# Four residual layers on eight cores: bias parts in two rows, shared fills, high parts first, a shorter gate, another order of steps

**Profiler page.** How to read it: one execution, slowest core, us unless ns; L and a number is a source line. 1 busy time by engine, 2 the same in 40 slices (tenths; PEclk the granted TensorE clock), 3 DMA queues, 4 the chain that set the end, 5 groups by cost and what they waited for, 6 DMA issues and landing times. The chain is left out here.

```text
span 180.3 us, 2833 instructions; the slowest of 8 cores (175.7 to 180.3 us)
## 1 busy us (share of the span) xinstructions
PE 155.1 (86%) x972; PEld 123.2 (68%) x972; DVE 116.6 (65%) x251; ACT 107.4 (60%) x221; POOL 104.9 (58%) x108
## 2 busy tenths in 40 slices
PE   6467998689799998777799599999999999999980
PEld 5254786577576875574568477887888888778760
DVE  2199377979989999999655856731104128476684
ACT  2381889999999999672238563161486425614320
POOL 8855799900506697552037879420979955945411
PEclk9988699999999999999999999999999999999998
DMA  4983633420300437092102435403156653000002
GB/s 126 263 252 123 233 116 112 140 106 0 115 5 0 155 140 230 16 327 68 62 4 81 154 116 196 153 4 116 54 179 191 210 185 116 2 0 0 4 6 110
DMA packets 6354, 20.14 MB, mean 112 GB/s; under 512 B 706, under 2 KB 1090, under 8 KB 6340
## 3 DMA queue, kind: packets, MB, share of 16 engines
q1 hardware_dynamic: 6340, 19.96, 33.9%
HBM read 19.43 MB, written 0.52 MB: 111 GB/s over the span
## 5 line engine op out<-in xcount | busy, mean ns | idle before, releaser
L397 POOL TENSOR_TENSOR weights_hi_lo<-weights_raw,weights_hi_lo 128x512 fp32r<-128x512 f32 x65 | 82.0, 1288 | 38.3 <-ACT weights_hi_lo L451 38.3
L312 PE MATMUL bank<-weights_hi_lo,xT_hi_lo 128*128 128x512 f32 (+1 forms) x336 | 77.0, 369 | 6.7 <-DVE weights_hi_lo L583 4.4
L312 PEld LDWEIGHTS bank<-weights_hi_lo,xT_hi_lo 128*128 128x128 f32 x336 | 56.4, 195 | 18.9 <-ACT xT_hi_lo L455 2.6
L451 ACT ACTIVATE weights_hi_lo<-weights_raw 128x512 fp32r<-128x512 f32 x69 | 40.8, 631 | 15.6 <-PE bank L925 7.5
L499 ACT ACTIVATE probs<-bank,minus_max 128x128 f32<-128x128 f32 (+1 forms) x64 | 22.5, 463 | 0.3 <-DVE minus_max L645 0.3
L932 PE MATMUL bank<-weights_hi_lo,hT_hi_lo 128*128 128x512 f32 x72 | 19.8, 400 | 0.0
L533 ACT ACTIVATE hT_hi_lo<-bank 128x512 fp32r<-128x512 f32 (+2 forms) x12 | 6.5, 542 | 20.9 <-PE bank L320 19.8
L390 POOL TENSOR_TENSOR back_rstd<-back_mean_var,minus_half 128x1 f32<-128x1 f32 x8 | 4.4, 548 | 25.0 <-DVE back_mean_var L589 24.7
L925 PE MATMUL bank<-weights_hi_lo,hT_hi_lo 128*128 128x512 f32 (+1 forms) x66 | 17.8, 402 | 0.0
L645 DVE TENSOR_REDUCE minus_max<-bank 128x2 f32<-128x512 f32 (+1 forms) x24 | 16.3, 683 | 1.3 <-PE bank L862 1.1
L733 DVE TENSOR_TENSOR hT_hi_lo<-bank,hT_hi_lo 128x512 fp32r<-128x512 f32 (+3 forms) x14 | 8.2, 592 | 12.8 <-ACT hT_hi_lo L533 12.3
(11 more groups left out here) (113 smaller groups left out, 210.3 us busy)
## 6 DMA issues: line engine op xcount, KB each, us to landing
weights_raw<-w SPq DMA_DIRECT2D x33, 512.0 KB, 3.5
weights_raw<-w SPq DMA_DIRECT2D x3, 256.0 KB, 6.5
x<-x SPq DMA_DIRECT2D x2, 256.0 KB, 5.1
late_rows<-rows SPq DMA_DIRECT2D x1, 512.0 KB, 3.8
out<-x SPq DMA_DIRECT2D x2, 256.0 KB, 2.0
constants_f<-cf SPq DMA_DIRECT2D x1, 147.0 KB, 2.9
constants_bf<-cb SPq DMA_DIRECT2D x1, 64.0 KB, 7.9
local_point<-rows SPq DMA_DIRECT2D x1, 64.0 KB, 4.4
```

The lines of the kernel that those rows point to most:

```text
L312: ins = pe.matmul(bank, xT[t][:, a, k * P:(k + 1) * P], weight(name, k, b, per_pair), start=n == 0 and x == 0, stop=final and n == 3 and x ...
L397: pool.tensor_tensor(lo, full, hi.bitcast(F32), ALU.subtract).then_inc(w_lo, 1)
L451: act.activation(hi, full, ACT.Copy).then_inc(w_hi, 1)
```

**Starting point.**

| | before |
|---|---|
| time, median of 3 runs | 182.39 us (182.18 to 182.72) |
| time of the profiled execution | 182.05 us |
| its span on the slowest core (the other cores from 175.7 us) | 180.3 us |
| TensorE matmuls busy | 155.1 us (86%) |
| VectorE busy | 116.6 us (65%) |
| ScalarE busy | 107.4 us (60%) |
| GpSimd busy | 104.9 us (58%) |
| DMA | 20.14 MB, mean 112 GB/s |

**Task.**

```python
def layer0_attn(h):                    # per core: one of 8 sequences, 256 x 512
    qkv = (h @ w_qkv.T + b_qkv).reshape(S, 8, 6, 16)      # 8 groups: 4 q, 1 k, 1 v
    q, k = rope(q), rope(k)                               # 32 heads of 16
    p = softmax(causal(q @ k.T / 16))
    return (p @ v) @ w_dense.T + b_dense

def layer0_ffn(x):
    top_vals, top_idx = top_k(x @ gate_W.T, 2)            # 28 experts
    gate_full = scatter(softmax(top_vals), top_idx)
    h = einsum('nd,erd->ner', x, lora_A) * (2 * gate_full)[:, :, None]
    return x @ base_W.T + einsum('ner,eor->no', h, lora_B)

def layer1_attn(x):                                       # powers 1..6 of x @ gate_w.T - local_point
    ...                                                   # + silu(x @ Wg.T) * (x @ Wu.T) @ Wd.T, 1248 wide
def layer1_ffn(x):
    x1, x2 = split(x @ w12.T + b12)
    return (silu(x1) * x2) @ w3.T + b3

for f in (layer0_attn, layer0_ffn, layer1_attn, layer1_ffn):
    x = x + layernorm(f(layernorm(x)))
```

**Patch.**

- The bias's raw row is read in two equal rows by one DMA; ScalarE multiplies by a column that is 0 in row 0 and 1 in row 1, and the subtraction of that from the raw rows then leaves the high part in row 0 and the low part in row 1: two rows in place of 33. The 33-row buffer and its fill are gone.
- The fills of ones, of the zero parts of q and k and of the ones beside v move from GpSimd to VectorE; the remaining ones stand first on GpSimd.
- The low parts of weight pair 2 move from GpSimd to VectorE (`FIRST_LO` 2 to 3).
- `kv` and `q` take all products with high weight parts of a half before those with low weight parts, and wait for each kind apart.
- The gate is built without a normalization of each weight; the division is done in the product with the experts.
- `ORDER` is another list (its first seven lines are shown of each).

```diff
--- before.py
+++ after.py
@@ -45,12 +45,11 @@
 HALF_PAIR = PAIR["fuse"] + 3
 RAW, RING = 4, 13
-FIRST_LO = 2
-BIAS_LO = 32
-BROWS = BIAS_LO + 1
+FIRST_LO = 3
+BROWS = 2
 BQ, BKV, BDENSE, BOUT = 0, QW, QW + 2 * KW, QW + 2 * KW + H
 NBIAS = BOUT + H
@@ -67,43 +66,43 @@
 ORDER = """
-warm.0 stats.0 norm.0 w.0 stats.1 warm.1 warm.2 xlo.0 warm.3 warm.4 warm.5 warm.6 warm.7 xhi.0 bias.0 warm.8
-warm.9 w.0.1 warm.10 warm.11 w.1 lntr.0 w.1.1 w.2 kv.0 w.2.1 norm.1 ropek.0 warm.12 warm.13 warm.14 rope.0 w.3
-evac.0 kv.0.1 xlo.1 xhi.1 kv.0.2 w.3.1 bias.0.1 warm.15 w.4 qlo.0 ropek.1 w.4.1 max.0 max.1 w.5 kv.0.3 kkeep.0
-warm.16 rope.1 qhi.0 warm.17 w.5.1 warm.18 q.0 max.2 orders.0 plo.0 max.3 lntr.1 qlo.1 w.6 max.4 evac.1 q.0.1
-q.0.2 qkeep.0 plo.1 q.0.3 qkeep.0.1 ktr.0 q.1 kv.1 w.6.1 kv.1.1 max.5 w.7 q.1.1 qkeep.0.2 warm.19 exp.0 exp.1
-plo.2 ctx.1 phi.0 kv.1.2 kv.1.3 kkeep.1 qtr.0 max.6 qhi.1 qtr.0.1 qtr.0.2 scores.0 plo.3 plo.4 q.1.2 max.7
-scores.1 exp.2 q.1.3 exp.3 probt.0 phi.1 ktr.1 qtr.0.3 phi.2 qkeep.0.3 exp.4 scores.2 phi.3 ctx.3 probt.1 exp.5
...
+stats.0 warm.0 warm.1 bias.0 warm.2 norm.0 warm.3 stats.1 warm.4 w.0 warm.5 warm.6 warm.7 w.0.1 xhi.0 norm.1
+xlo.0 w.1 w.1.1 warm.8 warm.9 w.2 w.2.1 warm.10 ropek.0 warm.11 evac.0 warm.12 warm.13 move.0 w.3 xhi.1 w.3.1
+w.4 warm.14 bias.0.1 w.4.1 lntr.0 warm.15 rope.0 w.5 qhi.0 warm.16 kv.0 kv.0.1 kkeep.0 evac.1 warm.17 xlo.1
+qkeep.0 qlo.0 qkeep.0.1 kv.0.2 lntr.1 kv.0.3 w.5.1 ropek.1 warm.18 warm.19 q.0 qkeep.0.2 q.0.1 max.0 qkeep.0.3
+max.1 q.0.2 exp.0 q.0.3 exp.1 phi.0 q.1 rope.1 kkeep.1 max.2 ktr.0 exp.2 plo.0 phi.1 exp.3 q.1.1 kv.1 max.3
+plo.1 kv.1.1 phi.2 max.4 kv.1.2 kv.1.3 q.1.2 qtr.0 qtr.0.1 qtr.0.2 ctx.1 qtr.0.3 plo.2 exp.4 scores.0 scores.1
+q.1.3 ktr.1 max.5 probt.0 scores.2 scores.3 plo.3 phi.3 probt.1 qlo.1 pv.0 max.6 qhi.1 phi.4 plo.4 exp.5 exp.6
...
 """
@@ -222,6 +222,7 @@
         k_tables, q_tables = tables(128), tables(192)
         iota = cf[:, 256:256 + NE]
         disc = cf[:, 288:288 + NORD]
+        second_row = cf[0:BROWS, 294:295]
         identb, mask = cb[:, 0:128], cb[:, 128:256]
@@ -257,6 +258,8 @@
         HALVES = (((0, 0, 0), (0, 0, 1), (1, 0, 0), (1, 0, 1)), ((2, 0, 0), (2, 0, 1), (3, 0, 0), (3, 0, 1)),
                   ((0, 1, 0), (1, 1, 0)), ((2, 1, 0), (3, 1, 0)))
+        HIGH_FIRST = (((0, 0, 0), (1, 0, 0), (2, 0, 0), (3, 0, 0)), ((0, 0, 1), (1, 0, 1), (2, 0, 1), (3, 0, 1)),
+                      *HALVES[2:])
         def halves(i, h):
@@ -301,12 +304,16 @@
             n = 2 * H // per_pair
             return ring[:, (PAIR[name] + k // per_pair) % RING, a, (k % per_pair) * n:(k % per_pair + 1) * n]
-        def product(pe, bank, t, name, n, lo_done, count, done, per_pair=2, final=True):
-            passes = HALVES[n]
+        def product(pe, bank, t, name, n, lo_done, count, done, per_pair=2, final=True, order=HALVES):
+            passes = order[n]
             for x, (k, a, b) in enumerate(passes):
-                if n < 2 and b == 0 and k % (per_pair // 2) == 0:
-                    split_wait(pe, PAIR[name] + k // per_pair, k % per_pair // (per_pair // 2))
+                if n < 2 and k % (per_pair // 2) == 0:
+                    pair, half = PAIR[name] + k // per_pair, k % per_pair // (per_pair // 2)
+                    if order is HIGH_FIRST and b == 0:
+                        pe.wait_ge(w_hi, halves(pair, half))
+                    elif order is HIGH_FIRST or b == 0:
+                        split_wait(pe, pair, half)
                 if n == 2 and x == 0 and lo_done is not None:
                     pe.wait_ge(lo_done[t], count)
                 ins = pe.matmul(bank, xT[t][:, a, k * P:(k + 1) * P], weight(name, k, b, per_pair),
@@ -339,11 +346,9 @@
             sp.dma_start(X[0][:, :], xr[0]).then_inc(s_x[0], 16)
             sp.dma_start(cf[:, :], cons_f).then_inc(s_cf, 16)
+            sp.dma_start(bias_raw[:, :], row_in[:, :]).then_inc(s_brow, 16)
             load(0)
             sp.dma_start(X[1][:, :], xr[1]).then_inc(s_x[1], 16)
-            sp.wait_ge(s_init, 1)
-            for at in (0, BIAS_LO):
-                sp.dma_start(bias_raw[at:at + 1, 0:NBIAS], row_in[:, :]).then_inc(s_brow, 16)
             load(1)
             load(2)
             sp.dma_start(cb[:, :], cons_b).then_inc(s_cb, 16)
@@ -364,26 +369,13 @@
         def _(pool):
             ch = Chain(pool, chain_pool)
             ch.link(pool.memset(mhalf[:, :], -0.5))
-            pool.memset(bias_raw[:, 0:NBIAS], 0.0).then_inc(s_init, 1)
-            def fill_first():
-                for h in range(2):
-                    ch.link(pool.memset(KTt[64 - 64 * h:128 - 64 * h, :, h, :].bitcast(F32), 0.0))
-            def fill_bias():
-                for parts in (bqkv, blate):
-                    pool.memset(parts[:, :].bitcast(F32), 0.0)
-                pool.memset(ones[:, :].bitcast(F32), 1.0).then_inc(s_init, 1)
-            def fill_parts():
-                pool.memset(qp[:, :, 3, :].bitcast(F32), 0.0)
-                for t in range(TILES):
-                    pool.memset(kp[t][:, :, 3, :].bitcast(F32), 0.0)
-                    ins = pool.memset(vp[t][:, :, :], 1.0)
-                ins.then_inc(s_init, 1)
+            for parts in (bqkv, blate):
+                ins = pool.memset(parts[:, :].bitcast(F32), 0.0)
+            ins.then_inc(s_init, 1)
+            pool.wait_ge(s_init, 1)
+            for h in range(2):
+                pool.memset(KTt[64 - 64 * h:128 - 64 * h, :, h, :].bitcast(F32), 0.0).then_inc(s_init, 1)
+                pool.wait_ge(s_init, h + 2)
             def rstd(t, n, var_done, mv, rs, done):
                 pool.wait_ge(var_done[t], n + 1)
@@ -407,7 +399,7 @@
                 part = lambda n: vp[t][:, :, n * HD:(n + 1) * HD]
                 full, rest = (b.rearrange("p (g d) -> p g d", d=HD) for b in (vf[t][:, :], vr[:, :]))
                 pool.wait_ge(kv_taken[t], 1)
-                pool.wait_ge(s_init, 3)
+                pool.wait_ge(s_ones, 1)
                 if t:
                     pool.wait_ge(vp_ready[0], 1)
                 ch.link(pool.tensor_copy(part(0), full))
@@ -421,7 +413,6 @@
                 pool.tensor_tensor(cfac[:, 1:NORD], disc[:, 0:NORD - 1], disc[:, 1:NORD],
                                    ALU.subtract).then_inc(cfac_diff, 1)
-            fill_first()
             orders()
             for step, i, n in STEPS:
                 if step == "w":
@@ -432,9 +423,6 @@
                     v_parts(i)
                 elif step == "stats" or step == "back" and n < 3:
                     rstd(i, 0 if step == "stats" else n + 1, fvar_done, mvf, rsf, frstd_done)
-                    if step == "stats" and i == 0:
-                        fill_bias()
-                        fill_parts()
                 elif step == "bstat":
                     rstd(i, n, bvar_done, mvb, rsb, brstd_done)
@@ -457,10 +445,10 @@
             def bias(n):
                 raw_row, parts = bias_parts(n)
-                low = slice(BIAS_LO, BROWS)
-                act.wait_ge(s_brow, 32)
-                act.wait_ge(s_init, 2)
-                act.activation(parts[low], raw_row[low], ACT.Copy).then_inc(bias_hi, 1)
+                act.wait_ge(s_brow, 16)
+                act.wait_ge(s_cf, 16)
+                act.wait_ge(s_init, 1)
+                act.activation(parts, raw_row, ACT.Identity, scale=second_row).then_inc(bias_hi, 1)
             def evac(t):
                 act.wait_ge(kv_done[t], 1)
@@ -475,7 +463,7 @@
             def kkeep(t):
                 act.wait_ge(ktr_done[t], 1)
-                act.wait_ge(s_init, 2)
+                act.wait_ge(s_init, 3)
                 for h in range(2):
                     rows = slice(64 * h, 64 * h + 64)
                     ins = act.activation(KTt[rows, :, h, t * P:(t + 1) * P],
@@ -484,9 +472,6 @@
             def qkeep(t, p):
                 act.wait_ge(qtr_done[t], p + 1)
-                if t == 0 and p == 0:
-                    act.wait_ge(bias_done, 2)
                 act.activation(QT[t][:, p, :], Qb[t][p][:, :], ACT.Copy).then_inc(qkept[t], 1)
             def exps(u):
@@ -575,6 +560,12 @@
         def _(dve):
             ch = Chain(dve, chain_dve)
             dve.memset(idle[:, :].bitcast(F32), 0.0).then_inc(warm_ready, 1)
+            dve.memset(ones[:, :].bitcast(F32), 1.0)
+            dve.memset(qp[:, :, 3, :].bitcast(F32), 0.0)
+            for t in range(TILES):
+                dve.memset(kp[t][:, :, 3, :].bitcast(F32), 0.0)
+                ins = dve.memset(vp[t][:, :, :], 1.0)
+            ins.then_inc(s_ones, 1)
             def w_rest(i, h):
                 if i < FIRST_LO:
@@ -706,22 +697,18 @@
                 dve.tensor_scalar(sm[:, 0:1], m8[t][:, 1:2], m8[t][:, 0:1], None,
                                   ALU.subtract).then_inc(diff_ready[t], 1)
                 ch.link(dve.max_index(i8[t][:, :], m8[t][:, :], lg))
-                dve.tensor_copy(idx[t][:, :], i8[t][:, 0:2])
```

(70 more changed lines are left out.)

12 lines of the change are left out of this document (1 added, 11 removed).

**Forecast.** Bounds: VectorE and ScalarE nearly full in attention, then TensorE full from about 110 us; gains come from reaching these earlier. 182.4 - 3.0 (start) - 0.3 (second tile's routing) = 179.1 us, range 176.5 to 182.0.

**Outcome.** The edit saved 2.9% of the run time.

| | before | after |
|---|---|---|
| time, median of 4 runs each | 182.56 us (182.18 to 183.55) | 177.38 us (176.96 to 178.00) |
| ratio, 95% interval | | 0.9711 (0.9661 to 0.9761) |
| time of the profiled execution | 182.05 us | 178.00 us |
| its span on the slowest core | 180.3 us | 176.2 us |
| VectorE busy | 116.6 us | 112.8 us |

What follows compares the result with a forecast made beforehand.

Steps and rivals of the forecast that it cites:

- 3.0 us off the first scores: Start of the kernel: first scores' product near 26 us in place of 28.91 us, 3.0 us net gained.
- The rival: Start, from the follow-up experiments: the order of VectorE's and ScalarE's queues set its length; no chance given.
- four things: Start: bias subtraction earlier, second normalization earlier, pair 2's parts off GpSimd, TensorE beginning on high parts; together 3.0 us net.
- the second tile's routing: Gate before the experts: two dependent steps fewer and one output moved give perhaps 1.0 us, of which 0.3 us counted.
- the first tile's routing: Gate of the first tile: claimed to be hidden, with no gain counted.
- the attention stage and TensorE's full stretch would only shift: Attention and the stretch from about 110 us: the change adds little to either; gains come from reaching them earlier.
- TensorE as full to the end: Last stage: from about 110 us TensorE is full, 19.97 of 20 us, and stays so to the end.
- The feared late weights: Dense stretch: late weight parts start TensorE's full stretch no sooner, 1.5 us new waits, 183.9 us; slower at chance 0.11.

**Why the time fell by 5.2 us, and where the prediction was right.**

The kernel went from 182.56 to 177.38 us (ratio 0.9711, interval 0.9661 to 0.9761). About 3.3 us come from the start, up to VectorE's first score maximum, where VectorE's subtractions no longer stand still beside GpSimd's. 1.9 us come from the shorter routing gate.

**The start.** The prediction took 3.0 us off the first scores, because VectorE's low parts of the weights (subtractions) were slowed by GpSimd's own subtractions. The direction held, and the size on the slowest core: in the two traces its first scores' product came at 26.73 in place of 28.91 us, and its way from the second tile's x to the first maximum fell from 19.8 to 16.7 us, 3.0 us, while x landed 0.8 us later in that execution. The cause is shown in kind: a subtraction of 0.68 us lasted 4.78 us beside three GpSimd subtractions before, and 0.69 us at most after; three subtractions put back on GpSimd, whose result nobody reads, made four parts last 5.03 instead of 2.50 us and that way 17.3 instead of 16.0 us on the middle one of the eight cores.

In size it is shown in part only. The added subtractions raised the time by just 0.7 us (178.05 us), because the device time is the slowest core's, and that core loses time to TensorE's clock as well. On cores where TensorE kept the higher of its two clocks (2.4 GHz) they cost 1.3 to 2.4 us: 17.3 us, against 15.3 to 16.0 us in the trace of the new kernel and 14.9 to 15.1 us in that with the old gate put back. The slowest core of the new kernel took 16.7 us without them, with TensorE's granted clock at 0.79 from 9 to 25 us. The gain at the start, with x's landing, was about 3.1 us on the slowest core and 2.3 us on the middle one, by the medians of 28 executions of the kernel before and four of the kernel after. That the slowest core gained just the 3.0 us of the prediction is partly luck: of the 2.3 us by which it lay over the middle core in the trace before, 1.4 us came with the long stretch and 0.9 us behind it, where TensorE ran at 1.2 GHz, a term that the prediction did not have.

The rival, that the second tile's normalization stood too late in the queues, fell for the device time: put back behind the low parts in the new kernel, it left the time at 177.45 us. It was not free on cores that kept 2.4 GHz, which took 15.9 to 16.2 us with it, against 15.3 to 16.0 us in the trace of the new kernel and 14.9 to 15.1 us in that with the old gate.

The Trainium skill, page "SBUF — State Buffer", section "Who interferes with whom", has a rule for this: a VectorE instruction with both inputs in SBUF contends with a GpSimd instruction that reads SBUF, and not with one that only writes. By that rule the trace agrees: on core 0 of the kernel before the first low part, beside GpSimd's fills, took 0.69 us, and the third, beside its bias subtraction, 1.93 us. Which of the two began first mattered too: the second part, begun 0.06 us ahead of that bias subtraction, took 0.69 us.

**How the start was cleaned.** The prediction counted four things: the bias subtraction earlier, the normalization earlier, pair 2 off GpSimd, high parts first. The last three were taken back one at a time, and none of them raised the time: 177.45 us with the late normalization, 176.68 us with pair 2 given back to GpSimd, 176.92 us with the old order of products. So the first is the one left standing; this is by elimination, for no run moved the bias subtraction alone. The new list of steps and the rest of the new code add up: the list alone gained 1.2 us (181.15 us, 182.36 us beside it), the new code with the old list 3.8 us (178.60 us), together 5.0 of the 5.2 us. The list alone leaves the middle core where it was (178.45 against 178.65 us), and in its trace the early bias step waits 2.52 us for the old DMAs of the bias's row and holds up the first normalization; the new code with the old list leaves the bias subtraction beside the low parts (17.4 us on the middle core), but no longer three GpSimd subtractions in a row.

**The gate: the step that failed in size.** The prediction priced the second tile's routing at perhaps 1.0 us, counted 0.3 us of it, and held the first tile's routing to be hidden. The gate is worth 1.9 us: with the old gate alone put back, the span behind the first maximum was 150.7 to 150.8 us on every core, as before, in place of 148.8 us. 0.65 us of that is the first tile's routing. It was not hidden, as VectorE was busy 7.73 of 8 us around it: with the old gate the second tile's logits came 0.6 us later behind the first score maximum. 1.25 us is the second tile's, all of which reached the end: TensorE waited 1.81 us for the gated experts before and waits 0.54 us now. Of the 1.25 us, 0.51 us is one selection that took 1.01 us beside GpSimd's subtractions and 0.50 us in the first tile.

**The stages behind.** That the attention stage and TensorE's full stretch would only shift was right but for the gate, whose 0.65 us were gained inside the attention stage: from the first to the ninth maximum it is 14.8 us before and 14.7 us after, and the new list alone left the span behind the first maximum at 150.8 us. The prediction read TensorE as full to the end; its last product ends 5.1 us before the end, before and after. The feared late weights did not bite, although GpSimd's low part of pair 7 now begins at 50.3 us on the slowest core (before: 34.6 us).

**What it cost.** The bias row's DMA now stands ahead of the second tile's x, whose issue moved from 2.58 to 2.95 us. Its first statistics came at 8.8 to 9.1 us on the middle core in the three traces with the old DMA order and at 9.2 to 9.8 us in the seven with the new one: about 0.6 us of the start given back. That the DMA order is the cause is not shown, as no run moved that DMA alone and x scatters by 1.1 to 2.6 us over the cores of a trace.

**What to carry to other kernels.**

Where VectorE and GpSimd both work on SBUF, look for the longest single instance of an instruction whose form otherwise takes the same time everywhere: here a maximum of 4.78 us over a median of 0.69 us was a collision, and moving the other engine's work out of that stretch paid. A short chain of small dependent VectorE steps cost its full length in a stage where VectorE was nearly full. Cut the traces of all cores at one event: if what lies behind it is equal on all, parts of a change can be priced there to a tenth of a microsecond, however much the start scatters. Where the slowest core sets the time, a step taken back alone may show nothing, because another loss on that core covers it; look at the undisturbed cores as well.
